# Expert rows fetched through a table of slots instead of scattered to their slots

## What was changed

Three parts. First, rows are stored in token order (`xrows`, behind one row of zeros), and a table of 8 x 5 columns holds for each slot the number of its token's row; GpSimd gathers each expert's tiles through it. The table is a sum of products of one-hot matrices on TensorE: place within a tile (by ScalarE, for the last group by VectorE) against tile of slots times token (by VectorE). Empty slots get row 0, the zeros. Second, the halves of the first weights get a place that the attention does not use, and those of expert 0 are made earlier, by ScalarE and GpSimd. Third, the low halves of the attention output of group NG - 2 are made by VectorE, and group NG - 3's slots come ahead of them.

```diff
-        xdisp = nc.dram_tensor("xdisp", [E * CAP + TOPK * B * L, ROW // 2], F32, kind="Internal").ap()
+        xrows = nc.dram_tensor("xrows", [1 + B * L, ROW // 2], F32, kind="Internal").ap()
...
+        W1H = cut([2, C, FF], F16)
+        W1L = cut([2, C, FF], F16)
         cut = Cut()
         W1S = cut([C, FF])
         W2S = cut([FM, D])
-        assert cut.at <= b_end
-        W1H = cut([2, C, FF], F16)
-        W1L = cut([2, C, FF], F16)
...
@@ sync
-            with sp.Fori(0, E * ST) as i:
-                sp.dma_start(xdisp[bass.ds(i * P, P), :], zrow).then_inc(zeroed, 16)
+            sp.dma_start(xrows[0:1, :], ZR[0:1, 0:ROW // 2]).then_inc(rows_stored, 16)
...
+            def store_rows(n):
+                ts = slice(n * GT, (n + 1) * GT)
+                dst = xrows[1 + n * G:1 + (n + 1) * G, :].rearrange("(t p) r -> p t r", p=P)
+                sp.wait_ge(r_rows, n + 1)
+                sp.dma_start(dst[:, :, 0:TAG_TOKEN], ROWS32[:, ts, 0:TAG_TOKEN]).then_inc(rows_stored, 16)
+                sp.wait_ge(tags_ready, n + 1)
+                sp.dma_start(dst[:, :, TAG_TOKEN:ROW // 2], ROWS32[:, ts, TAG_TOKEN:ROW // 2]).then_inc(rows_stored, 16)
             for n in range(NG):
                 sp.wait_ge(x3_ready, GT * (n + 1))
                 sp.dma_start(out[n * G:(n + 1) * G, :]..., X[:, GT * n:GT * n + GT, :]).then_inc(stored, 16)
-            sp.wait_ge(dispatched, 16 * TOPK * NT)
-            for s in range(ST):
-                sp.dma_start(XD32[:, 0, s], xdisp[s * P:(s + 1) * P, :]).then_inc(...)
-            load_rows(1, 1, True)
+                store_rows(n)
+            sp.wait_ge(xd_in[0][ST - 1], 16)
             load_weights(1, False)
@@ gpsimd
-                    if n == NG - 1:
-                        dispatch(NG - 4)
...
+            pool.wait_ge(x2_ready, GT * (NG - 1) + 1)
             split_rows(NG - 3)
             attend(NG - 1)
             split_rows(NG - 2)
-            for n in range(NG - 3, NG):
-                dispatch(n)
+            pool.wait_ge(w1_high, 1)
+            pool.wait_ge(x3_ready, GT * (NG - 1) + 1)
+            for c in range(C):
+                for q in range(2):
+                    fs = slice(q * FF // 2, (q + 1) * FF // 2)
+                    ins = nc.gpsimd.tensor_tensor(W1L[:, 0, c, fs], W1S[:, c, fs], W1H[:, 0, c, fs], ALU.subtract)
+            g(ins, w1_split)
+            def gather(e):
+                if e >= 2:
+                    pool.wait_ge(xd_ps, (e - 1) * ST)
+                    pool.wait_ge(didx_ready, e - 1)
+                for s in range(ST):
+                    nc.gpsimd.indirect_dma_start(XD32[:, e % 2, s], None, xrows,
+                                                 bass.IndirectOffsetOnAxis(TABLE[:, e, s:s + 1].bitcast(U32), 0))\
+                      .then_inc(xd_in[e % 2][s], 16)
...
+            pool.wait_ge(rows_stored, 16 * (1 + 2 * NG))
+            pool.wait_ge(table_ready, 1)
+            gather(0)
+            gather(1)
             for e in range(E):
                 if e + 1 < E:
                     split(e + 1, (e + 1) % 2)
+                if e + 2 < E:
+                    gather(e + 2)
                 send(e)
@@ scalar
+            def hot_places(n):
+                act.wait_ge(slots_ready, n + 1)
+                for i in range(TOPK * GT):
+                    ins = nc.scalar.activation(APART[:, i], K[:, K_PLACE:K_PLACE + P], ACT.Abs, bias=AWAY[:, n, i:i + 1])
+                a(ins).settle()
+                a(nc.scalar.activation(AT_PLACE[:, n * TOPK * GT:(n + 1) * TOPK * GT], APART, ACT.Relu, scale=-1.0, bias=1.0),
+                  hot_act)
...
             exps(NG - 1, 1)
+            hot_places(NG - 4)
             ones_over_den(NG - 1)
             high_o(NG - 1)
+            act.wait_ge(w1_in, 16)
+            a(nc.scalar.copy(W1H[:, 0], W1S), w1_high)
             rstd_group(NG - 2, r_stats, r_rstd)
+            copy_turned(NG - 2, xnTR, r_xn_ps, r_xnT)
             rows_high(NG - 2)
-            copy_turned(NG - 2, xnTR, r_xn_ps, r_xnT)
+            hot_places(NG - 3)
...
+            hot_places(NG - 2)
             softmax(NG - 1)
@@ tensor
+            def table(n):
+                pe.wait_ge(hot_ready, n + 1)
+                if n < NG - 1:
+                    pe.wait_ge(hot_act, n + 1)
+                if n == 0:
+                    take(TABLE_BANK)
+                for i in range(n * TOPK * GT, (n + 1) * TOPK * GT):
+                    ins = mm(PS[TABLE_BANK][:, 0:E * ST], AT_PLACE[:, i, :], TOKEN_AT[:, i, :], i == 0,
+                             i == NG * TOPK * GT - 1)
+                if n == NG - 1:
+                    ins.then_inc(table_ps, 1)
...
             places(NG - 2)
+            table(0)
+            table(1)
             logits(NG - 1)
+            keep_clock(7, 10)
             places(NG - 1)
+            keep_clock(7, 8)
+            table(2)
+            table(3)
-            pe.wait_ge(last_row, 1)
-            keep_clock(7, 28)
+            keep_clock(7, 18)
...
+                        if first and f == 0 and u:
+                            turn_rows(0, 0, 0, 3)
+                            turn_rows(0, 0, 0, 4)
...
-            for s in range(ST):
-                turn_rows(0, 0, 0, s, True)
+            for s in range(3):
+                turn_rows(0, 0, 0, s)
+                keep_clock(7, 3)
+            expert(0, 0, 0, False, True)
+            expert(1, 1, 0, False)
@@ vector: slots(n)
-                v(V.scalar_tensor_tensor(AWAY, POS, float(CAP), dumps[:, :, ts], ALU.is_ge, ALU.mult))
-                v(V.scalar_tensor_tensor(SLOT, POS, float(CAP), BASE, ALU.min, ALU.add)).settle()
-                v(V.tensor_tensor(IDX[:, :, ts], SLOT, AWAY, ALU.max), idx_ready)
+                v(V.tensor_copy(COUNT, POS)).settle()
+                v(V.tensor_tensor(SLOT, POS, BASE, ALU.add))
+                v(V.tensor_scalar(PLACE, COUNT, P - 1, None, ALU.bitwise_and)).settle()
+                v(V.scalar_tensor_tensor(away, POS, float(CAP), PLACE, ALU.is_ge, ALU.subtract),
+                  slots_ready if n < NG - 1 else None)
+                if n == NG - 1:
+                    v(V.tensor_tensor(pairs_of(AT_PLACE[:, here]), places, PLACE.unsqueeze(3).to_broadcast([P, TOPK, GT, P]),
+                                      ALU.is_equal))
+                v(V.tensor_tensor(SLOT, SLOT, away, ALU.add)).settle()
+                v(V.tensor_tensor(pairs_of(AT_TILE), tiles, SLOT.unsqueeze(3).to_broadcast([P, TOPK, GT, E * ST]),
+                                  ALU.is_equal)).settle()
+                v(V.tensor_tensor(pairs_of(TOKEN_AT[:, here]), pairs_of(AT_TILE), tokens, ALU.mult), hot_ready)
@@ vector: last groups
             two_best(NG - 3)
+            sums_there = keys_sums(NG - 1, 0, False)
             divide(NG - 2)
-            for c in range(C):
-                keys_values(NG - 1, c)
+            slots(NG - 3)
+            low_o(NG - 2)
+            key_features(NG - 1, 1)
+            queries_sums(NG - 1, 0, sums_there)
+            keys_values(NG - 1, 1)
...
-            slots(NG - 3)
...
-            for stage, hi, lo, high, done in ((W1S, W1H, W1L, w1_high, w1_split), (W2S, W2H, W2L, w2_high, w2_split)):
-                dve.wait_ge(high, 1)
-                v(V.tensor_tensor(lo[:, 0], stage, hi[:, 0], ALU.subtract), done)
+            dve.wait_ge(table_ps, 1)
+            v(V.tensor_copy(TABLE.rearrange("p e s -> p (e s)"), PS[TABLE_BANK][:, 0:E * ST]), table_ready)
+            dve.wait_ge(w2_high, 1)
+            dve.wait_ge(xd_in[0][ST - 1], 16)
+            v(V.tensor_tensor(W2L[:, 0], W2S, W2H[:, 0], ALU.subtract), w2_split)
```

More of the change, by code:

```diff
@@ L50 @@
 K_EXPERT = K_MASK + 6 * WIN
-K_DUMP = K_EXPERT + GT * E
-K_TOK = K_DUMP + 2 * NT
+K_PLACE = K_EXPERT + GT * E
+K_SLOT = K_PLACE + P
+K_TOK = K_SLOT + E * ST
 K_SPARE = K_TOK + NT
@@ L78, in constants @@
     tok = np.arange(NT)[None] * P + p[:, None]
-    for c in range(TOPK):
-        k[:, K_DUMP + c * NT:K_DUMP + (c + 1) * NT] = E * CAP + TOPK * tok + c
+    k[:, K_PLACE:K_PLACE + P] = np.arange(P)
+    k[:, K_SLOT:K_SLOT + E * ST] = P * np.arange(E * ST)
     k[:, K_TOK:K_TOK + NT] = 1 + tok
@@ L188, in build @@
         WST = sb("WST", [P, C * 3 * D])
-        ARENA = 33400
+        ARENA = 33660
         arena = sb("arena", [P, ARENA])
@@ L267, in build @@
         SUMS = cut([GT])
-        CHOICE, BASE, POS, SLOT, AWAY = (cut([TOPK, GT]) for _ in range(5))
-        IDX = cut([TOPK, NT], I32)
+        CHOICE, BASE, POS, SLOT = (cut([TOPK, GT]) for _ in range(4))
+        COUNT, PLACE = (cut([TOPK, GT], I32) for _ in range(2))
+        AWAY = cut([NG, TOPK * GT])
+        APART = WST[:, 0:TOPK * GT * P].rearrange("p (i n) -> p i n", n=P)
+        AT_PLACE = cut([NG * TOPK * GT, P], F16)
+        AT_TILE = WST[:, TOPK * GT * P:TOPK * GT * (P + E * ST)].rearrange("p (i n) -> p i n", n=E * ST)
+        TOKEN_AT = XNB[:, :, :].rearrange("p t d -> p (t d)")[:, 0:NG * TOPK * GT * E * ST // 2].bitcast(F16)\
```

(103 more changed lines are left out.)

12 lines of the change are left out of this document (5 added, 7 removed).

## The computation

```python
E, K, C = 8, 2, 640                      # experts, choices, rows an expert takes
probs = softmax(xr @ Wg)                 # xr: (2048, 256)
gate_vals, expert_idx = top_k(probs, K)
pos = place of each choice among those of its expert, in token order
kept = pos < C
dispatched[e, pos] = xr[token]           # only where kept
h = relu(dispatched[e] @ w1[e])          # 256 -> 1024
y = h @ w2[e]                            # 1024 -> 256
out[token] += gate_val * y               # for both choices
```

## Where the time went without the edit

| what | us |
|---|---|
| median of three runs | 575.54 |
| the profiled execution: time, span | 578.45, 576.3 |
| TensorE busy | 482.0 (84%) |
| VectorE busy | 339.4 (59%) |
| ScalarE busy | 259.0 (45%) |
| GpSimd busy | 234.9 (41%) |

### Its profile

How to read it: one execution, slowest core, us unless ns; L and a number is a source line. 1 busy time by engine, 2 the same in 40 slices (tenths; PEclk the granted TensorE clock), 3 DMA queues, 4 the chain that set the end, 5 groups by cost and what they waited for, 6 DMA issues and landing times.

```text
span 576.3 us, 10502 instructions
## 1 busy us (share of the span) xinstructions
PE 482.0 (84%) x4045; PEld 327.6 (57%) x4045; DVE 339.4 (59%) x804; ACT 259.0 (45%) x484; POOL 234.9 (41%) x159
## 2 busy tenths in 40 slices
PE   0769999799898899895746239999999999999992
PEld 0523556564444446444325226878787878888781
DVE  4996988645669579786899604252516162524320
ACT  1799464205384474570633206262625253534330
POOL 4100003222242242431746850647383939393822
PEclk9996999699898799997977559999999999999997
DMA  8000012044300000001712237273635546270412
GB/s 268 9 1 1 5 50 90 25 157 171 108 1 1 1 0 2 1 1 42 243 46 93 84 116 252 74 166 92 147 128 110 157 80 175 62 180 12 42 24 27
DMA packets 37382, 46.71 MB, mean 81 GB/s; under 512 B 3041, under 2 KB 33378, under 8 KB 37346
## 3 DMA queue, kind: packets, MB, share of 16 engines
q1 hardware_dynamic: 30050, 36.72, 20.1%
q0 software_dynamic: 7296, 9.51, 9.0%
HBM read 28.63 MB, written 17.58 MB: 80 GB/s over the span
## 4 chain that ended last, share of the span: by engine, by line
PE 63%; DVE 17%; ACT 7%; POOL 5%; issue 4%; DMA 2%; SPq 0%; DVEq 0%; POOLq 0%
PE psum L939 59%; POOL xdisp L533 3%; DVE arena L1613 3%; PE psum L1312 1%; PE psum L1139 1%; DVE XNB L386 1%; DMA X<-in_x 1%; DVE st L1365 1%; DVE arena L1621 1%; DVE arena L1624 1%; PE psum L967 1%; DVE arena L1610 1%; POOL arena L515 1%; DVE XNR L386 1%; DVE mv L1360 1%
## 5 line engine op out<-in xcount | busy, mean ns | idle before, releaser
L939 PE MATMUL psum<-arena 128*128 128x256 f16 (+6 forms) x2680 | 251.0, 261 | 4.7 <-issue 2.2
L939 PEld LDWEIGHTS psum<-arena 128*128 128x128 f16 (+5 forms) x2680 | 188.8, 104 | 55.7 <-issue 12.0
L1824 DVE SCALAR_TENSOR_TENSOR arena<-psum,arena 128x320 f16<-128x320 f32 x128 | 62.9, 492 | 140.6 <-ACT arena L917 140.3
L561 POOL TENSOR_TENSOR arena<-arena 128x2048 f16<-128x2048 f32 x14 | 63.0, 4518 | 77.8 <-DVE arena L1835 77.8
L917 ACT ACTIVATE arena<-psum 128x320 f16<-128x320 f32 x128 | 55.9, 437 | 41.0 <-PE psum L939 37.5
L570 POOL DMA_INDIRECT out<-arena x40 | 62.3, 1558 | 23.3 <-ACT arena L926 13.7
L926 ACT ACTIVATE arena<-psum,arena 128x256 f32<-128x256 f32 x40 | 18.9, 473 | 84.4 <-PE psum L939 84.4
L500 POOL TENSOR_TENSOR arena<-arena 128x512 f16<-128x512 f32 (+1 forms) x24 | 28.0, 1171 | 49.5 <-ACT arena L800 49.5
L533 POOL DMA_INDIRECT xdisp<-arena x32 | 36.0, 1125 | 22.4 <-DVE arena L1730 13.7
L939 PE MATMUL psum<-downQ,arena 128*128 128x256 f16 x192 | 31.5, 319 | 7.1 <-DVE X L1657 4.5
L939 PE MATMUL psum<-w1H 128*128 128x256 f16 x118 | 18.7, 319 | 17.2 <-POOL ones L532 17.2
(11 more groups left out here) (216 smaller groups left out, 816.4 us busy)
## 6 DMA issues: line engine op xcount, KB each, us to landing
arena<-in_w SPq DMA_DIRECT2D x16, 1024.0 KB, 5.6
xdisp<-ZR SPq DMA_DIRECT2D x40, 130.0 KB, 2.1
arena<-xdisp SPq DMA_DIRECT2D x7, 650.0 KB, 5.5
X<-in_x SPq DMA_DIRECT2D x4, 512.0 KB, 7.3
out<-X SPq DMA_DIRECT2D x4, 512.0 KB, 6.2
WST<-in_downT SPq DMA_DIRECT2D x1, 768.0 KB, 4.8
WST<-in_wqkv SPq DMA_DIRECT2D x1, 768.0 KB, 4.4
WST<-in_gateT SPq DMA_DIRECT2D x1, 704.0 KB, 6.0
```

What stands on the lines that cost most here:

```text
L561: g(nc.gpsimd.tensor_tensor(lo[:, par], stage, hi[:, par], ALU.subtract), done)
L939: return nc.tensor.matmul(o, l, r, start=start, stop=stop)
L1824: v(V.scalar_tensor_tensor(FL[:, f, us], PS[2 + 2 * (f % 2) + u][:, 0:CW], 0.0, FH[:, f, us], ALU.max, ALU.subtract), fl_ready)
```

## Expected

GpSimd's scatter queue was taken to delay expert 0, with TensorE the chain from there. First product 348.3 to 336 gives 12.3 us, less 1.5 for late tiles, or 11: 564.5 us, between 558 and 571.

## Timing with the edit

Run time went down by 1.1%.

The kernel after takes 568.91 us (median of 21 runs, 563.61 to 573.12) against 577.25 us before (median of 21 runs in the same sessions). The ratio is 0.9886 with a 95% interval of 0.9859 to 0.9913, that is 5 to 8 us and best 6.6 us; it leaves out disturbed runs, which the medians contain. The profiled execution took 569.68 us with a span of 567.8 us.

The account below looks back on a forecast made before the run.

Parts of the forecast that it names:

- the scatters' queue is what ends last: Before expert 0: slots ready at 324.4, but GpSimd's queued row scatters run until 340.23 and delay the first product to 348.26.
- the first product would come at 336 us: Start of expert 0: table at about 328.7, three gathers at 1.27 us, 2.5 us landing, 1 us turning.
- the 12.3 us of the sum: Start of expert 0: first product moves from 348.3 to 336, a gain before the tiles 3 and 4 loss.
- 0.9 and 0.4 had been put: Making the table behind group 3's places: 0.9 us of table products and 0.4 us for the copy.
- tiles 3 and 4 come late: In expert 0: its later tiles arrive after the first product and cost it about 1.5 us.
- the 2.5 us that the sum puts behind the issue: Before expert 0's first product: the three gathers were given 2.5 us to land.
- the short scan: The 6.79 us scan beside GpSimd's work shortens again, but first-weights copy and VectorE low halves take most; nothing counted.
- GpSimd would fit into 27.3 us an expert: In the experts: gathers 6.4 us, splits 9.0 and sends 9.3 make 24.7 of 27.3 us, fitting narrowly.
- The way to the other side: In the experts: gathers at twice scatter price, GpSimd 31 us, six experts lose 3.5 each, 586 us; slower overall 0.06.
- rows reaching memory late: Before the first gather: rows late in memory could cost another 1 to 3 us.

## Afterwards

### Why the prediction came out as it did

The main cause of the outcome is the one that was forecast: before the change the experts waited for GpSimd, which issued the last 24 of 32 scatters one after another at 1.275 us each (0.97 us and 0.30 us of issue; three of them took longer, up to 2.50 us), the last at 340.23, although the last slots were known at 324.4. With 8 of these scatters left out, the kernel before took 565.37 us, ratio 0.9795, and the time from the last group's two-best search to the first expert's product fell by 9.9 us for 10.2 us of scatters. The fetch through the table alone, with the other two parts undone, took 569.73 us, ratio 0.9865, against 0.9886 (0.9859 to 0.9913) for the whole change. The measured 568.91 us lies in the range of 558 to 571 and above the 564.5 us that was named; the gain was 6.6 us by the ratio and had been put at 11. In the profiled executions the first product came 12.3 us sooner behind the routing, as forecast, and the experts then took 4.6 us longer, which leaves 7.7 us.

Point by point:

- That the scatters' queue is what ends last, and that the first product would come at 336 us in place of 348.26: it came at 336.44. From the last group's two-best search to the first product the stretch fell from 27.6 to 15.3 us, so the 12.3 us of the sum stand, but in part by errors that cancel. The table was ready 6.7 us behind the start of that search, where the sum had 8.1 (its products took 0.46 us and its copy 0.21, for which 0.9 and 0.4 had been put). Against that, GpSimd began 0.88 us behind the copy, for which the sum had nothing, and from the end of the third gather's issue to the first product it took 4.1 us in place of 3.5.
- That tiles 3 and 4 come late and cost expert 0 about 1.5 us: this term was mis-sized, and it is the step that failed. From the first product to the last, the experts took 221.6 us in place of 217.0: 4.6 us, 3.1 more than the term. About 2.5 us of it are there at the full clock, since with TensorE kept busy by more idle products the stretch still took 219.5 us. They are more than a wait for the landing. In that kernel the products that need tiles 3 and 4 started 3.23 us behind the first product, in place of 0.8: the fifth tile was there after 1.9 us, and its turning by TensorE and ScalarE's copies of the two tiles (1.07 us), which now stand between expert 0's products, took the rest. The fifth tile landed 4.3 to 4.7 us after its issue began (3.75 us behind the end of its issue in the kernel after); the 2.5 us that the sum puts behind the issue are a scatter's, counted from the start of its issue. Of the remaining 2.1 us, 1.8 are expert 0's products at half the clock: in the profiled execution the granted clock was 0.50 (1.2 GHz) from 334 to 343, after TensorE had been 0.9 to 1.0 us busy of every 2 us from 330 to 334, and 42 products took 7.67 us in place of 5.88. The prediction had no term for the clock. Of five profiled kernels with the same idle products in front of expert 0, two had this slow start and three had not, so it is not known how many of the measured executions had it. That expert 1's gathers delay the fifth tile was tried: with them held back it landed after 4.3 us, as it also did in two kernels that held nothing back, and the time did not fall (570.21 us).
- That the short scan (6.79 us to 1.49) would be eaten up by ScalarE's copy of the first weights and the low halves on VectorE, and would count for nothing: that nothing was won there is so. From the feed-forward's last addition to the last two-best search the kernel took 59.8 us in place of 57.7, and two kernels that do the same work in that stretch, the one before and the one before with the last group's scatters left out, also lie 2.2 us apart (57.7 and 59.9). So the stretch shows neither a gain nor a loss. One loss within it stands clear of chance, and the prediction had not named it: GpSimd's low halves of the first weights lengthened two small operations of VectorE from about 0.2 us to 1.1 us each, and the last 9.1 us of the stretch became 10.1 to 11.2. Behind it the early weights give back 1.3 us. What ScalarE's copy (1.8 us) cost, and what the new order of VectorE's work saved, lies within chance. With the first weights made as before the kernel took 565.51 us, ratio 0.9803 (0.9733 to 0.9874), so the early split is a likely loss, and no run shows it as part of the gain.
- That GpSimd would fit into 27.3 us an expert with the gathers, narrowly: it does. Two splits of 4.5 us, five gathers at 0.95 + 0.30 us and five sends at 1.56 + 0.30 us are 24.6 us, it is idle for 2.6 to 2.8 us ahead of each split, and TensorE's period stayed 27.25 us. The way to the other side, gathers at twice the scatters' price, did not occur; in the profiled execution one gather of the first ten took 2.91 us, beside VectorE's low halves.
- That rows reaching memory late could delay the first gather by 1 to 3 us: they did not. The gather started 0.88 us behind the copy of the table, which was the last thing it waited for, and the scatters before had started 0.78 us behind their slots.

The timeline of GpSimd in the kernel after, one expert of the steady part:

```profile
384.51 9.00 POOL L566 TENSOR_TENSOR arena<-arena 128x2048 f16<-128x2048 f32 x2 [2.77 <-DVE arena L1913]
393.67 1.01 POOL L559 DMA_INDIRECT arena<-xrows,arena  x1 [0.16 <-issue]
...
411.76 9.00 POOL L566 TENSOR_TENSOR arena<-arena 128x2048 f16<-128x2048 f32 x2 [2.62 <-DVE arena L1913]
```

Where the scan's time had gone is a case of the two engines in each other's way: in the kernel before it began at 287.64 and ended at 294.52, one microsecond after a block of four GpSimd operations that ran without a gap from 287.87 to 293.43. The timelines of both engines in the kernel before:

```profile
287.64 6.88 DVE L1613 TENSOR_TENSOR_SCAN arena<-dec,arena 128x512 f32<-128x512 f32 x1
```

```profile
287.87 2.27 POOL L515 TENSOR_TENSOR arena<-arena 128x512 f16<-128x512 f32 x2
290.09 2.12 POOL L521 TENSOR_TENSOR arena<-XNR,arena 128x1024 f16<-128x1024 f32 x1
292.17 1.26 POOL L508 TENSOR_TENSOR arena<-arena 128x512 f32<-128x512 f32 x1
```

With the last group's scatters left out another scan met three of these operations (279.35 to 283.71) and took 5.78 us, until 284.79. The Trainium skill, "SBUF — State Buffer", section "SBUF: two separate sides", says that VectorE and GpSimd share a pair of ports under an exclusive lock, which an operation of VectorE with two inputs in SBUF also needs beside a GpSimd operation that reads SBUF. The trace agrees for the scan, and for the small operations of 1.1 us beside GpSimd's halves. The scan isn't always held until the block ends: with only the fetch changed, a scan beside two low-half subtractions took 1.95 us (283.45 to 285.40), and of the two one took 2.07 us in place of 1.15. What decides between the two cases is not shown.

### What to carry to other kernels

A queue of small indirect DMAs has a price per call, here 1.275 us for 128 rows of 1040 bytes; if the consumer waits for the whole queue, as here for 32, turn it round so that it waits for the first few calls that it needs. Count then what the consumer meets when it starts early: the landing of the last piece under a train of such calls (4.3 to 4.7 us here, where the last scatter took 2.48), the turning and copying of late pieces, which now stand between its products, and a TensorE that has idled while it waited and starts at half its clock. Work moved to an earlier place is free only if no engine on the chain there runs it or is held up beside it.

### What the runs showed of the hardware

- Five gathers in a train land ever later: in the kernel after, the first three tiles could be turned 3.1, 3.4 and 3.6 us after their issues began (the first from 328.67 to 331.73), and the fifth was there after 4.70 us. In five other kernels the fifth took 4.3 to 4.7 us; with no gather behind it it took 4.32. The Trainium skill, "DMA: Bandwidth & Descriptors", section "Anatomy of one DMA — SWDGE (gpsimd) path", gives 2.0 us plus the bytes over 436 GB/s, an estimate of 2.3 us for such a tile of 133 KB; the last scatter of the kernel before agrees with 2.48 us, the gathers do not, and for them the measurement decides.
- A gather cost GpSimd no more than a scatter (0.95 against 0.97 us), and 2.91 us where VectorE's low halves of 2.29 us (338.72 to 341.01) ran beside it. The two kernels with late weights show it for the first gather as well: 2.34 us beside VectorE's subtraction of 2.28 us, in place of 1.17.
- In the kernel after, TensorE's granted clock fell from 1.00 to 0.50 within the wait for the tiles (between 333 and 334), although 3 idle products stood behind each of the first three; with 12, 12 and 6 there, and more ahead of the first tile and around the last two, it stayed at 1.00 from 330 on.
- The same work from the feed-forward's last addition to the last two-best search took 57.7 and 59.9 us in two profiled executions, and the work ahead of it 262.9 and 256.6 us.
